# A projection written out, with two items' stacks loaded inside it and one key stack for both sides of the diagonal

### What does this kernel compute?

```python
def _L0_attn_ref(x, Wqkv, bqkv, Wout, bout):
    n_heads = 16
    B, L, D = x.shape                       # 2, 2048, 256
    head_dim = D // n_heads
    qkv = (x @ Wqkv + bqkv).reshape(B, L, 3, n_heads, head_dim)
    q, k, v = (qkv[:, :, 0], qkv[:, :, 1], qkv[:, :, 2])
    scores = jnp.einsum('bqhd,bkhd->bhqk', q, k) / math.sqrt(head_dim)
    pos = jnp.arange(L)
    bias = -jnp.abs(pos[None, :] - pos[:, None]).astype(jnp.float32)
    slopes = jnp.asarray(_alibi_slopes(n_heads))
    scores = scores + slopes[None, :, None, None] * bias[None, None]
    probs = jax.nn.softmax(scores, axis=-1)
    out = jnp.einsum('bhqk,bkhd->bqhd', probs, v).reshape(B, L, D)
    return out @ Wout + bout
...
x = _layernorm(x + _L0_attn_ref(x, L0_attn_Wqkv, L0_attn_bqkv, L0_attn_Wout, L0_attn_bout), axis=-1)
x = _layernorm(x + _L0_ffn_ref(x, L0_ffn_router_w, L0_ffn_router_b, L0_ffn_experts_inter, L0_ffn_experts_out), axis=-1)
```

### What was edited?

The loops of the projection are written out. The transfers of the weights and of the two biases get semaphores of their own, and the first transposes and the first operations wait only for what they read. The parts of a chunk's quarter are stored in one transfer instead of three, in a DRAM tensor with the part ahead of the head. The bound and the shift are made for each batch by itself: the first batch's during chunk 4, the second's at the end; the second's shift is widened and stored in the attention. The stacks move to buffers that live through both phases. Item 0 is loaded from ScalarE's queue after chunks 4 and 5, item 1 from SyncE's queue after chunk 6. The key stack is held once: it has the position rows for one side and then, in twelve more rows, twice those of the other side (doubled on ScalarE and put to DRAM during chunks 1 and 2), so that scores left of the keys take 123 rows, right of them 111, and the block on the diagonal 99. Half of the near-bias rows are made after chunk 3. The diff below is cut; `widen_shift` makes the three parts of one batch's shift and writes them over 512 columns, as the old code did for both.

```diff
+def load_q_stack(sp, t, parts_dram, q_pos, h, b, k, q_row):
+
+    q_st, stack_in = t["q_stack"][k], t["stack_in"][k]
+    head = slice(h, h + 1) if isinstance(h, int) else bass.ds(h, 1)
+    cols = slice(b * L, (b + 1) * L)
+    row = 0
+    for part, times in Q_PARTS:
+        sp.dma_start(q_st[row:row + times * HD, :],
+                     parts_dram[0, part, head, :, cols].broadcast_to([times, HD, L])).then_inc(stack_in, 16)
+        row += times * HD
+    sp.dma_start(q_st[q_row:ROWS_RIGHT, :], q_pos[head, q_row - ROW_M:, :].rearrange("h r n -> (h r) n"))\
+      .then_inc(stack_in, 16)
+    sp.dma_start(q_st[ROWS_RIGHT:ROWS_LEFT, :], q_pos[head, 3:, :].rearrange("h r n -> (h r) n")).then_inc(stack_in, 16)
+
+
+def load_k_stack(sp, t, parts_dram, k_pos, h, b, k):
+
+    k_st, stack_in = t["k_stack"][k], t["stack_in"][k]
+    head = slice(h, h + 1) if isinstance(h, int) else bass.ds(h, 1)
+    cols = slice(b * L, (b + 1) * L)
+    row = 0
+    for parts in K_PARTS:
+        rows = parts * HD
+        sp.dma_start(k_st[row:row + rows, :], parts_dram[1, 0:parts, head, :, cols]).then_inc(stack_in, 16)
+        row += rows
+    sp.dma_start(k_st[ROW_M:ROWS_RIGHT, :], k_pos[head, RIGHT, :, :].rearrange("h r n -> (h r) n")).then_inc(stack_in, 16)
+    sp.dma_start(k_st[ROWS_RIGHT:ROWS_LEFT, :], t["turn_rows"][head, :, :].rearrange("h r n -> (h r) n"))\
+      .then_inc(stack_in, 16)
+
+
+def load_stacks(sp, t, parts_dram, q_pos, k_pos, h, b, k, q_row):
+
+    load_q_stack(sp, t, parts_dram, q_pos, h, b, k, q_row)
+    load_k_stack(sp, t, parts_dram, k_pos, h, b, k)
...
-            with sp.Fori(0, NCH // 2) as i:
-                for par in range(2):
+            for half in range(2):
+                heads = slice(half * TURN_HEADS, (half + 1) * TURN_HEADS)
+                sp.dma_start(turn[half][:, :], k_pos[heads, LEFT, 3:, :]).then_inc(turn_in[half], 16)
+            for n in range(NCH):
+                for m in range(4):
+                    sp.wait_ge(lo_done, n * 4 + m + 5)
+                    sp.dma_start(parts_dram[m // 2, :, (m % 2) * 8:(m % 2) * 8 + 8, :, n * CH:(n + 1) * CH]
+                                 .rearrange("p h d n -> (h d) p n"), split[m][:, :, :]).then_inc(parts_out[m], 16)
+                if n == 2:
+                    for half in range(2):
+                        sp.wait_ge(turn_done, half + 1)
+                        sp.dma_start(t["turn_rows"][half * TURN_HEADS:(half + 1) * TURN_HEADS, :, :]
+                                     .rearrange("h r n -> (h r) n"), turn[half][:, :]).then_inc(turn_out, 16)
+                if n == SHIFT_AT + 1:
+                    sp.wait_ge(shift_done, 1)
+                    sp.dma_start(shift_dram[0, :, :, :].rearrange("h r n -> h r n"), shift_w[:, 0, :, :])\
+                      .then_inc(shift_out, 16)
+                    sp.wait_ge(shift_out, 16)
+                    load_shift_rows(sp, t, shift_dram, ITEMS[0][1], 0, 0)
+                if n == SHIFT_AT + 2:
                     for m in range(4):
-                        sp.wait_ge(lo_done, i * 8 + par * 4 + m + 5)
-                        for part in range(3):
-                            sp.dma_start(parts_dram[m // 2, (m % 2) * 8:(m % 2) * 8 + 8, part, :,
-                                                    bass.ds((i * 2 + par) * CH, CH)],
-                                         split[m][:, part, :]).then_inc(parts_out[m], 16)
+                        sp.wait_ge(parts_out[m], 16 * (QG + 1))
+                    sp.wait_ge(turn_out, 32)
+                    b, h = ITEMS[1]
+                    load_stacks(sp, t, parts_dram, q_pos, k_pos, h, b, 1, ROW_POS)
+                    load_shift_rows(sp, t, shift_dram, h, b, 1)
             for m in range(4):
-                sp.wait_ge(parts_out[m], 48 * (NCH + 1))
-            sp.wait_ge(shift_done, 1)
-            sp.dma_start(shift_dram.rearrange("b h r n -> h b r n"), shift_w[:, :, :, :]).then_inc(shift_out, 16)
-            sp.wait_ge(shift_out, 16)
+                sp.wait_ge(parts_out[m], 16 * (NCH + 1))
...
             transposes(0, 0)
-            with pe.Fori(0, NCH // 2 - 1) as i:
...
+            for n in range(NCH):
+                for m in range(4):
+                    sp.wait_ge(lo_done, n * 4 + m + 5)
+                    sp.dma_start(parts_dram[m // 2, :, (m % 2) * 8:(m % 2) * 8 + 8, :, n * CH:(n + 1) * CH]
+                                 .rearrange("p h d n -> (h d) p n"), split[m][:, :, :]).then_inc(parts_out[m], 16)
+                if n == 2:
+                    for half in range(2):
+                        sp.wait_ge(turn_done, half + 1)
+                        sp.dma_start(t["turn_rows"][half * TURN_HEADS:(half + 1) * TURN_HEADS, :, :]
+                                     .rearrange("h r n -> (h r) n"), turn[half][:, :]).then_inc(turn_out, 16)
+                if n == SHIFT_AT + 1:
+                    sp.wait_ge(shift_done, 1)
+                    sp.dma_start(shift_dram[0, :, :, :].rearrange("h r n -> h r n"), shift_w[:, 0, :, :])\
+                      .then_inc(shift_out, 16)
+                    sp.wait_ge(shift_out, 16)
+                    load_shift_rows(sp, t, shift_dram, ITEMS[0][1], 0, 0)
+                if n == SHIFT_AT + 2:
                     for m in range(4):
-                        sp.wait_ge(lo_done, i * 8 + par * 4 + m + 5)
-                        for part in range(3):
-                            sp.dma_start(parts_dram[m // 2, (m % 2) * 8:(m % 2) * 8 + 8, part, :,
-                                                    bass.ds((i * 2 + par) * CH, CH)],
-                                         split[m][:, part, :]).then_inc(parts_out[m], 16)
+                        sp.wait_ge(parts_out[m], 16 * (QG + 1))
+                    sp.wait_ge(turn_out, 32)
+                    b, h = ITEMS[1]
+                    load_stacks(sp, t, parts_dram, q_pos, k_pos, h, b, 1, ROW_POS)
+                    load_shift_rows(sp, t, shift_dram, h, b, 1)
             for m in range(4):
-                sp.wait_ge(parts_out[m], 48 * (NCH + 1))
-            sp.wait_ge(shift_done, 1)
-            sp.dma_start(shift_dram.rearrange("b h r n -> h b r n"), shift_w[:, :, :, :]).then_inc(shift_out, 16)
-            sp.wait_ge(shift_out, 16)
+                sp.wait_ge(parts_out[m], 16 * (NCH + 1))
             sp.wait_ge(blank_out, 32)
 
         @block.tensor
@@ -333,8 +412,6 @@
             pe.sem_inc(v_mm, 4)
             pe.sem_inc(n_mm, 2)
             pe.wait_ge(t["ident_done"], 2)
-            pe.wait_ge(of_done, 4)
-            pe.wait_ge(scaled, 2)
             def transposes(i, par):
                 pe.wait_ge(x_in[par], i * 16 + 16)
                 for k in range(2):
@@ -355,15 +432,14 @@
                                        start=(k == 0), stop=(k == 1))
                     mm.then_inc(qk_mm, 1)
 
-            def v_product(i, par):
-                for pair in range(2):
-                    pe.wait_ge(v_done, i * 4 + par * 2 + pair + 1)
-                    for s in range(2):
-                        tok = (pair * 2 + s) * P
-                        for k in range(2):
-                            mm = pe.matmul(ps[:, 6 + pair, s * D:(s + 1) * D], xT[par][:, k, tok:tok + P],
-                                           w[:, k, 2 * D:3 * D], start=(k == 0), stop=(k == 1))
-                    mm.then_inc(v_mm, 1)
+            def v_product(i, par, pair):
+                pe.wait_ge(v_done, i * 4 + par * 2 + pair + 1)
+                for s in range(2):
+                    tok = (pair * 2 + s) * P
+                    for k in range(2):
+                        mm = pe.matmul(ps[:, 6 + pair, s * D:(s + 1) * D], xT[par][:, k, tok:tok + P],
+                                       w[:, k, 2 * D:3 * D], start=(k == 0), stop=(k == 1))
+                mm.then_inc(v_mm, 1)
 
             def norms(i, par):
 
@@ -377,21 +453,19 @@
 
 
             transposes(0, 0)
-            with pe.Fori(0, NCH // 2 - 1) as i:
-                for par in range(2):
-                    qk(i, par)
-                    v_product(i, par)
+            pe.wait_ge(scaled, 2)
+            for n in range(NCH):
+                i, par = divmod(n, 2)
+                qk(i, par)
+                v_product(i, par, 0)
+                if n < NCH - 1:
+                    v_product(i, par, 1)
                     transposes(i + par, 1 - par)
-                    norms(i, par)
-            last = NCH // 2 - 1
-            qk(last, 0)
-            v_product(last, 0)
-            transposes(last, 1)
-            norms(last, 0)
-            qk(last, 1)
-            v_product(last, 1)
-            norms(last, 1)
-            pe.wait_ge(b_step, 4)
+                if n == 0:
+                    pe.wait_ge(of_done, 4)
+                norms(i, par)
+            v_product(NCH // 2 - 1, 1, 1)
+            pe.wait_ge(b_step, BOUND_STEPS * B + 1)
             pe.transpose(ps[0:1, 0, 0:H], worst[:, :], t["ident"][0:H, 0:H]).then_inc(b_T, 1)
...
```

(200 more changed lines are left out.)

26 lines of the change are left out of this document (11 added, 15 removed).

### Where does the old version spend its time?

The page is one execution under the profiler, slowest core; times in us unless marked ns, Lnnn a source line. Parts: engine busy times, 40 slices in busy tenths (PEclk is TensorE's granted clock), DMA queues, the critical chain, the costliest instruction groups (busy, mean ns, idle before and its releaser), DMA issues. The chain is left out here.

```text
span 1226.0 us, 35940 instructions
## 1 busy us (share of the span) xinstructions
PE 1075.5 (88%) x15545; PEld 696.1 (57%) x15545; DVE 444.8 (36%) x944; ACT 808.9 (66%) x776; POOL 277.8 (23%) x415
## 2 busy tenths in 40 slices
PE   6998199999999999998999999999688369999990
PEld 3554075556576564674566566565477336666660
DVE  4778114542342232233453243232353811111115
ACT  4444199989989999897999999999244411111115
POOL 2332021222112111121122212111350143333220
PEclk9999599999999999998999999999887579999995
DMA  5554623435442342226333423300432414444317
GB/s 177 168 161 127 121 66 64 95 58 97 77 74 53 70 77 55 51 52 154 70 78 74 96 57 74 73 9 8 149 134 69 136 53 103 103 107 104 89 22 278
DMA packets 77164, 112.96 MB, mean 92 GB/s; under 512 B 11376, under 2 KB 61424, under 8 KB 77008
## 3 DMA queue, kind: packets, MB, share of 16 engines
q1 hardware_dynamic: 67408, 99.12, 32.8%
q0 software_dynamic: 5376, 7.34, 3.4%
q10 hardware_dynamic: 4224, 4.19, 1.1%
HBM read 76.45 MB, written 29.98 MB: 87 GB/s over the span
## 5 line engine op out<-in xcount | busy, mean ns | idle before, releaser
L749 ACT ACTIVATE prob<-ps 128x1536 f32<-128x1536 f32 (+4 forms) x504 | 667.9, 1455 | 66.2 <-PE ps L705 64.2
L705 PE MATMUL ps<-q_stack,k_stack 111*32 111x512 bf16 (+13 forms) x6848 | 436.0, 310 | 41.3 <-DMA q_stack<-shift_rows 26.8
L729 PE MATMUL ps<-prob,v_head 128*32 128x128 f32 (+7 forms) x7228 | 440.0, 340 | 7.1 <-issue 7.1
L705 PEld LDWEIGHTS ps<-q_stack,k_stack 111*32 111x32 bf16 (+3 forms) x6848 | 222.0, 96 | 222.7 <-ACT prob L749 109.2
L729 PEld LDWEIGHTS ps<-prob,v_head 128*32 128x32 f32 x7228 | 248.4, 110 | 84.9 <-issue 26.2
L760 POOL TENSOR_TENSOR prob<-prob,near_bias 128x128 f32<-128x128 f32 x256 | 125.6, 494 | 599.3 <-ACT prob L749 599.0
L760 DVE TENSOR_TENSOR prob<-prob,near_bias 128x128 f32<-128x128 f32 x256 | 79.3, 317 | 491.2 <-ACT prob L749 491.1
L1555 ACT ACTIVATE hT<-ps 128x512 f32<-128x512 f32 x28 | 16.7, 598 | 153.0 <-PE ps L1518 149.2
L778 DVE RECIPROCAL o_rec<-o_den 128x128 f32<-128x128 f32 x128 | 113.0, 923 | 0.6
L1518 PE MATMUL ps<-xeT,w 128*128 128x512 f32 x224 | 99.8, 604 | 0.7 <-issue 0.7
L1530 PE MATMUL ps<-w,hT 128*128 128x256 f32 x448 | 97.9, 379 | 0.0
(11 more groups left out here) (144 smaller groups left out, 594.3 us busy)
## 6 DMA issues: line engine op xcount, KB each, us to landing
qk_parts<-split SPq DMA_DIRECT2D x96, 128.0 KB
k_stack<-qk_parts SPq DMA_DIRECT2D x32, 384.0 KB
k_stack<-qk_parts SPq DMA_DIRECT2D x32, 256.0 KB
w<-L_ffn_experts_inter_dram SPq DMA_DIRECT2D x7, 1024.0 KB, 6.2
w<-n_L_ffn_experts_out_dram SPq DMA_DIRECT2D x7, 1024.0 KB, 10.1
q_stack<-qk_parts SPq DMA_DIRECT2D x32, 192.0 KB
xin<-in_L_attn_x_dram ACTq DMA_DIRECT2D x8, 512.0 KB, 5.1
q_stack<-qk_parts SPq DMA_DIRECT2D x32, 128.0 KB
```

The costliest lines, as they stand in the source:

```text
L705: mm = pe.matmul(ps[k:k + keys, SLOT_BANKS * (c % 2) + bank, col:col + z - a], k_st[n % STACKS][0:rows, ver, kb * P + k:kb * P + k + keys] ...
L729: mm = pe.matmul(ps[32 * g:32 * g + 32, 6 + n % 2, column:column + width * times], vh[n % 2][:, kb, :], moving, start=g not in begun, stop ...
L749: act.activation(prob[:, c % RING, 0:at + z - a], ps[:, bank:bank + SLOT_BANKS, :].rearrange("p c n -> p (c n)")[:, 0:at + z - a], ACT.Exp ...
```

### What were the times without the change?

| | us |
|---|---|
| median of 3 runs | 1230.9 (1224.8 to 1234.5) |
| the profiled execution | 1227.85 |
| its span in the trace | 1226.0 |
| TensorE busy | 1075.5 (88%) |
| ScalarE busy | 808.9 (66%) |
| VectorE busy | 444.8 (36%) |
| GpSimd busy | 277.8 (23%) |

### What was predicted before the run?

TensorE was taken to set the projection's pace, waits the seam, and one long chain of scores and exponentials the attention. Sum: 1230.9 - 22 - 3 - 2 + 5, about 1209 us, range 1196 to 1220.

### Did it help?

The kernel now needs 2.8% less time.

The changed kernel took 1197.4 us (median of 4 runs, 1191.6 to 1199.9) against 1231.4 us before (the three runs above and one more): a ratio of 0.972, with an interval of 0.967 to 0.978. The profiled execution took 1199.86 us, its span is 1197.8 us.

The account below looks back on a forecast made before the run.

Parts of the forecast that it names:

- the seam between projection and attention: From the last norm matmuls to the attention's first matmul: that matmul at about 125 instead of 147, minus 22 us.
- The seam's remainder: Behind the last norms: second bound and its test, about 3 us, then the end of the last parts' stores and phase change.
- keep its work and only to start earlier: In the attention: one long chain of scores and exponentials, its work unchanged, only its start earlier; no term of its own.
- 3 predicted: At the start: transposes no longer wait 11.0 us for the scaled bias, so the first query-key product starts some 3 us earlier.
- 2 us gained and 5 us lost: Written-out loop seams may give 2 us; added copies, near rows and issues on ScalarE and a widening on VectorE cost 5.
- The feared way to slower: Last four projection chunks: item loads and ScalarE's issues block stores and evacuations, some 8 us more each, near 1241 us; slower 0.04.

Follow-up runs that it names:

- the second trace: The changed kernel run once more with no edit, to get another trace: 1192.3 us, ratio 0.973 to the kernel before.

### Why was the prediction right, and where it was short?

The change made the kernel 34 us faster (1231.4 to 1197.4 us; ratio 0.972, 0.967 to 0.978), where 1209 us was predicted, with a range of 1196 to 1220. The direction and the place were right; one term was missing and one was a little too large. That the time stayed in the range, 1.4 us above its lower end, is partly luck: the missing term alone was worth 8.6 to 14.4 us.

- **The main cause is the seam between projection and attention, and it was foreseen.** The attention's first matmul was predicted at about 125 us instead of 147. It came at 129.9 us in one trace and at 127.6 in another, against 147.2 and 149.6 before: 17.4 and 22.0 us earlier, where 22 was predicted. With the early loads of items 0 and 1 undone and all else kept, the first matmul came 11.2 us later and the kernel took 11.5 us more (1203.8 against 1192.3 us). In that run the loads were still issued at 122.4 us instead of 129.3, since the widening and the store of the shift are off the path: 6.9 us of the seam are theirs.
- **The seam's remainder was put too low.** The prediction allowed some 3 us for the bound and its test, and then some 4 us for the end of the last stores and the change of phase. The test is over at 122.5 us, but the attention starts 7.4 us later, because SyncE still waits for the last stores: item 1's loads lie ahead of them in its queue, and they take 9 us to land. With these loads behind the stores they took 2.6 us, and the first matmul came at 125.8 instead of 127.6 us; then the issue of the loads themselves held the phase. A queue that must be drained before a phase ends pays for all that is put on it, early loads too.
- **The attention was said to keep its work and only to start earlier; this is the step that failed.** It became 8.6 us shorter in one pair of traces (719.5 to 710.9 us) and 14.4 us in the other (720.7 to 706.3). The single key stack did it: put alone into the kernel before, it shortened the attention from 719.5 to 705.2 us and made the kernel 11.5 us faster, though its projection ended later. The prediction had no term for the key loads, as if they were free. Their price stood in the view of TensorE's waits, but not under a load's name: 11.4 us of TensorE's idle time put down to "issue", in eight holds. They went to 0.2 us with one key stack alone, and to 0.8 to 2.4 us in the changed kernel and in its two variants with the early loads undone or put behind the last stores. The longest holds cost more than their length: at the three longest of the two traces before (4.2, 3.0 and 2.1 us) the granted clock fell from 2.4 to 1.2 GHz for 6.8, 6.8 and 3.4 us.
- **The projection came out about as summed.** The first query-key product started 3.7 us earlier (3 predicted). Against the 2 us gained and 5 us lost that were predicted for the rest, 2.3 to 4.2 us of net loss showed: the last norms start 0.5 us later than before in one trace and 1.4 us earlier in the other. A part of it is the clock: in the first trace two query-key products ran with 3.4 us at 1.2 GHz and took 8.8 and 8.7 us instead of 7.1, in the second trace one did (8.8 us), before none. The feared way to slower, some 8 us lost in each of the last four chunks to loads that block the stores, did not come: from the start of the fifth query-key product to that of the eighth it took 42.2 us instead of 37.9.

```profile
q1 hardware_dynamic: 151, 0.50, 97.8%
q8 instruction: 1, 0.02, 2.8%
```

By these times TensorE stood waiting for code that came late behind data. This is read from 20 holds out of 20; no run delayed the code alone. Not every busy stretch made a hold: in the kernel before 25 of the 113 code packets began behind 3 us with the data queue over 80% busy, with one key stack alone 9, and in the changed kernel 1, the one of its hold, which stands behind three loads of 512 KB of tokens.

The bytes alone are not the cause: a run that loaded all key parts a second time, into a spare tile, moved as many bytes as the kernel before (48.3 against 47.5 MB) without a single hold. What that run did not have is the form of the old load, one transfer that writes each row twice and reads the old DRAM layout; the DMA engines were busy 33.2% of the attention with it, and 23.1% in that run. How much of this each of the two makes is open: written once, 36.8 MB out of the old layout took 23.1%, and 36.5 MB out of the new one 18.4%.

### What carries over to other kernels?

Idle time that the profile puts down to nothing ("issue") still has a price that can be removed: look at what the DMA engines were doing ahead of it, and at the packets of instruction code, before calling a transfer free. Loading a second phase's first operands inside the first phase is worth most of their landing time, here 11 us of 16, but these loads are better kept off a queue ahead of stores that the phase has to wait for: here the stores took 9.1 us to land behind them instead of 2.6. When a constant part of an operand differs between two uses, extra rows that are used by one of them and left out by the other can cost less than a second copy, as they did here.

### What did the runs show that was not expected?

Loads that wrote each row to two places, out of the old DRAM layout, kept the DMA engines far busier than their bytes: 47.5 MB at 33.2% against 48.3 MB at 23.1% when the copies were separate transfers out of the new one. By the times of the packets TensorE waited for its own instruction code, up to 4.2 us at a time, and its waits named no such thing. And its score matmuls over 123 rows instead of 111 cost nothing that can be seen: with 512 columns the mean of one is 383 ns over 111 rows before and 383 ns over 123 rows after.
